# Reordering the first transfers of queries and keys in a transformer block of three attention and feed-forward stages

### What is the reference?

```python
# x: (2, 1024, 128); 16 heads of 64 in attention A; feed-forward width 512
x = x + attn_a(layernorm(x))    # causal, softmax(q k^T / 8) v, then @ Wo + bo
x = x + ffn(layernorm(x))       # relu(x w1 + b1) w2 + b2
x = x + attn_b(layernorm(x))    # one head, W_qk and ALiBi, causal
x = x + ffn(layernorm(x))

def attn_a(x):
    q = einsum('bse,hed->bhsd', x, Wq) + bq[None, :, None, :]
    k = einsum('bse,hed->bhsd', x, Wk) + bk[None, :, None, :]
    v = einsum('bse,hed->bhsd', x, Wv) + bv[None, :, None, :]
    scores = einsum('bhsd,bhtd->bhst', q, k) / sqrt(64)
    scores = where(causal, scores, -inf)
    out = einsum('bhst,bhtd->bhsd', softmax(scores), v)
    return out.transpose(0, 2, 1, 3).reshape(B, S, 16 * 64) @ Wo + bo
```

### Which lines change?

Head 0's transfers of `k_hh` (two) are issued once the two high halves of its keys are written, that of `q_hl`'s upper rows once all four high halves are, and that of its lower rows once all four low halves are; these four count on a semaphore of their own, `first_moved`, and TensorE's maxima of head 0 wait for it alone. `k_l1` of head 0, head 1's keys, `q_hm` of head 0 and head 1's queries follow in that order; TensorE waits for head 0's `k_l1` and `q_hm` after the turn of its maxima, ahead of slot 0. Since head 0 now adds 16 and not 48 to `k_moved[0]` and `q_moved[0]`, the counts waited for on them are 32 less (`moved_by`). ScalarE, ahead of writing over `st_hi` for pair 1, also waits for `first_moved`.

```diff
--- before.py
+++ after.py
@@ -320,6 +320,7 @@
         fourths_ready, kl_zeroed, qm_zeroed = sem("fourths_ready"), sem("kl_zeroed"), sem("qm_zeroed")
 
         piece_full, piece_hi, piece_lo = sem("piece_full"), sem("piece_hi"), sem("piece_lo")
+        first_moved = sem("first_moved")
         k_moved = [sem("k_moved0"), sem("k_moved1")]
         q_moved = [sem("q_moved0"), sem("q_moved1")]
 
@@ -382,6 +383,10 @@
         def late_chunk(u, step=3):
 
             return u - step if u - step in LATE_CHUNKS else None
+
+        def moved_by(v, of_pair=48, ahead=32):
+
+            return of_pair * (v // 2 + 1) - (ahead if v % 2 == 0 else 0)
 
         def unit_heads(m):
 
@@ -431,11 +436,16 @@
             sp.dma_start(b1_sb[:, :], b1.rearrange("(m p) -> p m", p=P), allow_slow_non_contiguous=True).then_inc(small_in, 16)
             sp.dma_start(b2_row[:, :], b2.partition_broadcast(P)).then_inc(small_in, 16)
 
-            sp.wait_ge(piece_lo, 2)
-            move_k(0)
+            sp.wait_ge(piece_hi, 2)
+            sp.dma_start(k_hh[0:DH, 0, :], st_hi[0:DH, 0, :]).then_inc(first_moved, 16)
+            sp.dma_start(k_hh[DH:P, 0, :], st_hi[0:DH, 0, :]).then_inc(first_moved, 16)
+            sp.wait_ge(piece_hi, 4)
+            sp.dma_start(q_hl[0:DH, 0, :], st_hi[0:DH, 1, :]).then_inc(first_moved, 16)
+            sp.wait_ge(piece_lo, 4)
+            sp.dma_start(q_hl[DH:P, 0, :], st_lo[0:DH, 1, :]).then_inc(first_moved, 16)
+            sp.dma_start(k_l1[0:DH, 0, :], st_lo[0:DH, 0, :]).then_inc(k_moved[0], 16)
             move_k(1)
-            sp.wait_ge(piece_lo, 4)
-            move_q(0)
+            sp.dma_start(q_hm[0:DH, 0, :], st_hi[0:DH, 1, :]).then_inc(q_moved[0], 16)
             move_q(1)
             sp.wait_ge(piece_lo, 6)
             move_k(2)
@@ -477,8 +487,8 @@
                     sp.wait_ge(piece_lo, 4 * PAIRS)
                     sp.wait_ge(v_lo_done, VUNITS)
                     for n in range(2):
-                        sp.wait_ge(k_moved[n], 48 * PAIRS)
-                        sp.wait_ge(q_moved[n], 48 * PAIRS)
+                        sp.wait_ge(k_moved[n], moved_by(HEADS - 2 + n))
+                        sp.wait_ge(q_moved[n], moved_by(HEADS - 2 + n))
                     sp.dma_start(wo_raw[:, :, :], Wo.rearrange("(k p) e -> p k e", p=P)).then_inc(late_in, 16)
                     sp.dma_start(w1_raw[:, :], w1).then_inc(late_in, 16)
                     sp.dma_start(w2_raw[:, :, :], w2.rearrange("(m p) e -> p m e", p=P)).then_inc(late_in, 16)
@@ -621,8 +631,8 @@
                     if v < HEADS:
                         if n == 0:
 
-                            pe.wait_ge(k_moved[v % 2], 48 * (v // 2 + 1))
-                            pe.wait_ge(q_moved[v % 2], 48 * (v // 2 + 1))
+                            pe.wait_ge(k_moved[v % 2], moved_by(v))
+                            pe.wait_ge(q_moved[v % 2], moved_by(v))
                         max_tile(v, n)
 
                 def products(step):
@@ -713,8 +723,7 @@
                 pe.wait_ge(piece_lo, (2, 3, 4, 4)[m])
                 values(m, V_BANKS[m])
 
-            pe.wait_ge(k_moved[0], 48)
-            pe.wait_ge(q_moved[0], 48)
+            pe.wait_ge(first_moved, 64)
             pe.wait_ge(inv_done, 2)
             for n in range(QT):
                 max_tile(0, n)
@@ -733,6 +742,8 @@
                     last = nc.tensor.matmul(bank(6)[:, 0:1], wo_first[:, k, :], b_cols[:, 2, k:k + 1], start=(k == 0), stop=(k == OB - 1))
             last.then_inc(bo_full, 1)
             turn_maxima(0)
+            pe.wait_ge(k_moved[0], moved_by(0))
+            pe.wait_ge(q_moved[0], moved_by(0))
             pe.wait_ge(rows_ready, 1)
             pe.wait_ge(tri_ready, 2)
 
@@ -1138,8 +1149,10 @@
                 if half == 0 and pair:
 
                     moved = (k_moved, q_moved)[which]
-                    act.wait_ge(moved[0], 48 * pair)
-                    act.wait_ge(moved[1], 48 * pair)
+                    if pair == 1:
+                        act.wait_ge(first_moved, 64)
+                    for par in range(2):
+                        act.wait_ge(moved[par], moved_by(2 * (pair - 1) + par))
                 nc.scalar.activation(st_hi[:, which, BANK * half:BANK * (half + 1)], bank(src), ACT.Identity,
                                      bias=b_kq[:, which, pair % PP:pair % PP + 1]).then_inc(piece_hi, 1)
 
```

### What does the profiler show before the change?

The page is one execution under the profiler, slowest core; times in us unless marked ns, Lnnn a source line. Parts: engine busy times, 40 slices in busy tenths (PEclk is TensorE's granted clock), DMA queues, the critical chain, the costliest instruction groups (busy, mean ns, idle before and its releaser), DMA issues.

```text
span 577.0 us, 17876 instructions
## 1 busy us (share of the span) xinstructions
PE 528.2 (92%) x6844; PEld 369.8 (64%) x6844; DVE 444.7 (77%) x1383; ACT 468.5 (81%) x923; POOL 455.8 (79%) x446
## 2 busy tenths in 40 slices
PE   4688999899999999999999999997988998788886
PEld 3445666566676667666766667664788795546664
DVE  5588888788888888888888888887776575689822
ACT  3659889889988999899989999889873869473983
POOL 5658899678888888888888888896965956564995
PEclk9989999999999999999999999999989999899999
DMA  9423334232433333423334243358108000000001
GB/s 230 113 56 72 85 86 111 56 94 58 119 84 94 93 76 102 104 74 96 80 104 110 56 121 77 100 141 319 39 38 292 2 3 2 1 1 2 1 20 55
DMA packets 36435, 48.54 MB, mean 84 GB/s; under 512 B 10728, under 2 KB 17792, under 8 KB 36352
## 3 DMA queue, kind: packets, MB, share of 16 engines
q1 hardware_dynamic: 34240, 46.88, 29.6%
q10 hardware_dynamic: 2112, 0.54, 0.4%
HBM read 12.79 MB, written 9.44 MB: 39 GB/s over the span
## 4 chain that ended last, share of the span: by engine, by line
PE 65%; ACT 10%; DVE 9%; issue 8%; POOL 7%; DMA 1%; POOLq 0%; ACTq 0%; DVEq 0%
PE psum L555 9%; PE psum L611 9%; PE psum L612 9%; PE psum L509 6%; PE psum L511 6%; PE psum L510 6%; PE psum L591 5%; PE psum L593 5%; PE psum L592 5%; PE psum L614 2%; ACT xn L1130 2%; ACT p_hl L1202 2%; POOL h_lo L2077 2%; POOL p_hlb L2084 2%; POOL p_hl L2004 2%
## 5 line engine op out<-in xcount | busy, mean ns | idle before, releaser
L2004 POOL TENSOR_TENSOR p_hl<-p,p_hl 128x512 f16<-128x512 f32 x288 | 327.4, 1162 | 54.0 <-ACT p_hl L1202 50.6
L1481 DVE CUSTOM_DVE_ANT_0 max_junk<-psum,mask_s 128x1024 bf16<-128x1024 f32 (+7 forms) x256 | 190.2, 753 | 32.0 <-issue 31.8
L1201 ACT ACTIVATE p<-psum 128x512 f32<-128x512 f32 x288 | 178.2, 619 | 16.4 <-PE psum L614 14.1
L1202 ACT ACTIVATE p_hl<-psum 128x512 f16<-128x512 f32 x288 | 179.6, 624 | 0.0
L591 PE MATMUL psum<-v_all,p_hl 128*128 128x65 f16 x1152 | 125.5, 193 | 1.7 <-POOL p_hl L2004 1.7
L611 PE MATMUL psum<-q_hl,k_hh 128*128 128x512 f16 (+3 forms) x384 | 125.1, 326 | 1.4 <-ACT p_hl L1202 1.4
L592 PE MATMUL psum<-v_all,p_hl 128*128 128x64 f16 x1152 | 125.6, 193 | 0.0
L593 PE MATMUL psum<-v_all,p_hl 128*128 128x65 f16 x1152 | 125.2, 194 | 0.0
L612 PE MATMUL psum<-q_hm,k_l 128*128 128x512 f16 (+3 forms) x384 | 121.8, 326 | 0.0
L591 PEld LDWEIGHTS psum<-v_all,p_hl 128*128 128x128 f16 x1152 | 107.4, 98 | 16.7 <-POOL p_hl L2004 1.8
L592 PEld LDWEIGHTS psum<-v_all,p_hl 128*128 128x128 f16 x1152 | 106.7, 97 | 4.9
(11 more groups left out here) (205 smaller groups left out, 1109.1 us busy)
## 6 DMA issues: line engine op xcount, KB each, us to landing
k_hh<-st_hi SPq DMA_DIRECT2D x64, 128.0 KB, 2.3
o_scratch<-o_sb SPq DMA_DIRECT2D x16, 512.0 KB, 2.6
o_in<-o_scratch SPq DMA_DIRECT2D x4, 2048.0 KB, 10.5
k_l<-st_lo SPq DMA_DIRECT2D x32, 128.0 KB, 2.3
q_hl<-st_hi SPq DMA_DIRECT2D x32, 128.0 KB, 2.3
q_hl<-st_lo SPq DMA_DIRECT2D x32, 128.0 KB, 2.3
q_hm<-st_hi SPq DMA_DIRECT2D x32, 128.0 KB, 2.3
x_sb<-in_L_attn_a_x SPq DMA_DIRECT2D x4, 256.0 KB, 3.7
```

The costliest lines, as they stand in the source:

```text
L1201: nc.scalar.activation(p32[:, ring_at(u, r), :], src, ACT.Exp, scale=SCALE_A).then_inc(exp_done, 1)
L1202: nc.scalar.activation(p_hl[:, u % 2, 0, BANK * r:BANK * (r + 1)], src, ACT.Exp, scale=SCALE_A).then_inc(phi_done, 1)
L1481: nc.vector.tensor_tensor_reduce(out=max_junk[:, n % 2, 0:cols], in0=max_banks(v, j, 0, cols), in1=mask_s[:, S - cols:S], scale=1.0, scala ...
L2004: nc.gpsimd.tensor_tensor(p_hl[:, u % 2, 1, cols], p32[:, ring_at(u, r), :], p_hl[:, u % 2, 0, cols], ALU.subtract)\
```

### How fast was the old version?

| | |
|---|---|
| time, median of 3 runs | 578.79 us (577.55 to 579.03) |
| the profiled execution's own time | 579.0 us |
| its span in the profile | 577.0 us |
| TensorE matmul busy | 528.2 us (92%) |
| ScalarE busy | 468.5 us (81%) |
| GpSimd busy | 455.8 us (79%) |
| VectorE busy | 444.7 us (77%) |
| q_hl, q_hm, k_hh transfers, 128 KB each, issue to landing | 2.3 us (median) |
| 512-column product of a piece or value unit (L509), mean | 382 ns |
| chain that ended last: TensorE's share | 65% |

### What was predicted before the run?

The sync queue was taken to hold TensorE at the start of head 0's maxima, and the value products to set it afterwards. 578.79 - 3.05 = 575.7 us, range 573.8 to 577.9; faster 0.77, within 0.3% 0.19, slower 0.04.

### Faster or slower?

The kernel needs nearly the same time, 0.49% less.

The changed kernel takes 573.37 us (median of 9 runs, 572.20 to 575.97) where the kernel before takes 577.05 in the 9 runs beside it (574.99 to 579.03). The ratio is 0.9951 with a 95% interval of 0.9928 to 0.9975, so it is faster by 0.49%. 0.49% of 577.05 is 2.8 us, and the interval reaches from 1.4 to 4.2 us; the two medians are 3.7 us apart. The profiled execution's own time is 572.20 us, its span 570.4.

The account below looks back on a forecast made before the run.

Parts of the forecast that it names:

- The 3.05 us forecast: Start of head 0's maxima: with the transfers out of the path, it moves from 27.50 to 24.45 us.
- one block moving: Everything behind the start: later slots, 92% TensorE and tied to no absolute time, shift whole, keeping the 3.05 us.
- the way to no gain: Slot 0: longer low clock, or a later ScalarE or GpSimd wait, takes back 2 us or more; time 578.2 us.

### Why was the prediction right, and where it missed?

The kernel takes 573.37 us instead of 577.05, ratio 0.9951 (0.9928 to 0.9975). **The main cause is the order of the transfers in one queue.** TensorE used to start head 0's maxima when `q_hm` of head 0, ninth in the queue behind three transfers of head 1, had landed, at 27.50 us; now it starts at 24.39, directly behind its value products. Moving head 1's keys behind head 0's queries, and nothing else, starts them at 24.97 and gives a ratio of 0.9957 (0.9934 to 0.9979). The forecast was 575.7 us, 573.8 to 577.9, counted from 578.79, the median of the first 3 runs of the kernel before. In more runs that kernel took 577.05, so the measured 573.37 lies below that range as it is written; as a ratio, 0.9947 was forecast and 0.9951 measured.

- **What holds TensorE, and what holds it after.** The prediction said that the queue held it and that the value products would set the start at 24.45 us, with the transfers in by 23.5. The trace has 24.39 and no idle time ahead of it. With the early issue of the high halves undone the start was still 24.28, so it is indeed the value products that set it, and that early issue isn't shown to bring anything (ratio 0.9955 without it). The own semaphore alone, with the old order and gates, started the maxima at 26.25 us and brought 0.5 to 1.1 us at equal mean clock. The 3.05 us forecast were 3.11.
- **The part of it that was luck.** The prediction took the 25.04 us at which `q_hm` was issued for a property of the old order. 0.61 us of it came from the transfer two places ahead, which took 1.21 us to issue instead of 0.60 in that execution. With the old order and gates and only the own semaphore added, no issue took that long and the same `q_hm` went at 24.50. By that the start gives about 2.5 us (an estimate: 3.11 less 0.61), and the profile of the kernel after had no such issue ahead of its start.
- **That a us at the start is a us at the end.** Forecast as one block moving. The distance to the trace of before is 2.4 us at the second piece of slot 0, 2.5 at the turn of head 1's maxima and 2.8 at the last head's scores. Holding the start 4.0 us later than in the changed kernel, by one more wait ahead of it, moved the turn of head 1's maxima by 4.4 us, the last head's scores by 4.6 and the time by 5.6 (ratio to before 1.0048 instead of 0.9951), or by 4.7 and 4.4 at equal mean clock (0.988: 580.45 against 575.77; 0.994: 577.86 against 573.50, 2 or 3 runs each). The excess over 4.0 comes with more half clock. So the 32 slots absorb nothing of a shift.
- **What slot 0 took back.** The prediction named it as the way to no gain: a stretch of half clock at slot 0. It came, but took 0.6 us and not 2. Of 3.0 us at slot 0's first product (34.15 against 37.17), 2.4 were left at its second piece (38.45 against 40.81), since the half clock of 34 to 38 us lay on work alone, where before 0.58 us of it had lain on a wait. That is where the single block didn't hold, and the sum had put it at nothing. At equal mean clock the kernels are 2.3 us (0.988: 575.77 against 578.06) and 2.4 us (0.996 to 0.997: 572.24 against 574.66) apart, though those runs of before were not made beside those of the changed kernel. The ratio's 2.8 us (1.4 to 4.2) is too wide to tell 2.4 from 3.05.
- **The step that missed.** The prediction said that head 1's `k_l`, issued at 23.7, lands at 26.1, behind ScalarE's values (until 26.50), so that ScalarE's wait for it costs nothing. That wait is in the kernel before too, but there the transfer was issued at 22.51. After, it was issued at 23.68, and it ended ScalarE's wait at 27.59, 3.9 us later and not 2.4. ScalarE stood 0.95 us for it. That cost nothing only by a hair: its piece was there at about 28.28 (27.59 plus 0.69, what such a piece takes), when VectorE, in the middle of the maxima, came free at 28.30. The load on the queue isn't the reason. A transfer of 128 KB was issued every 0.64 us, which is 205 GB/s, and the DMA engines moved 210 GB/s with a busy share of 0.90 from 24 to 26 us:

```profile
24.00:26.00 2.00, 2.00 (x16) 1.18 (x14) 0.88 (x2) 2.00 (x6) 2.00 (x2) 1.00 0.90 210
```

  But with TensorE held back, the same row at the same pace (199 GB/s and 0.86 from 24 to 28 us) landed `k_l` 2.3 us after its issue at 23.46, so at about 25.8: there the prediction's 26.1 holds. The late landings come beside the long issues. In four of the six profiles one transfer of the row of twelve took 1.0 to 1.5 us to issue (in one of them a second one 0.93), and in these the transfers of the 1 to 2 us ahead of it, and itself, took 2.7 to 3.8 us to land; in the two without a long issue all twelve landed in 2.2 to 2.5 us. In each of the four a 16 KB packet of the queue that the profile calls "instruction" started within 0.3 us of the first long issue (at 25.32 in the changed kernel's, taking 0.93 us); in the other two it came at 29.4, behind the row. That this packet is the cause isn't tested.
- **The page and the transfer's time.** The Trainium skill, DMA: Bandwidth & Descriptors, section "Anatomy of one DMA", gives about 2.0 us fixed and the bytes at 436 GB/s for a transfer issued by GpSimd, which makes an estimate of 2.3 us for 128 KB. The median of these transfers, issued by the sync engine, agrees (2.3 us), and the 3.8 us of a transfer beside a long issue do not.

The gap of the two profiled spans, 6.6 us, is not the gain: 3.8 us of it arise after the last head's scores, where the profiled execution of before was granted 0.83 (420 to 430 us) and 0.77 (495 to 510 us) of the clock and that of after 1.00.

### What carries over to other kernels?

In a queue that issues one transfer after the other, put what the next product reads ahead of what it doesn't, and give it a semaphore that counts nothing else; look where the waiting engine's own previous work ends, since that is all there is to gain. Read the old start from more than one execution, or take a long issue ahead of it out of the sum: here 0.61 of 3.11 us were one. Then price every wait that moved behind with the slowest landing in the traces (here 3.8 us) beside the median (2.3), since some of the profiled executions met the one and some the other, and follow the shift through the first stage behind it, where a stretch of low clock can take a part of it. When two profiles of nearly equal kernels are compared, take the distance at a landmark ahead of the first stretch of half clock that only one of them met, because spans and single times hold that stretch too. The Trainium skill, DMA: Bandwidth & Descriptors, section "Why a DMA increments its semaphore by 16 and not by 1", adds that two transfers in flight on one semaphore can pass a count that the first has not yet earned, so a wait on a part of a shared count is no way to get the same; no run here shows that.

### What did the runs show of the hardware?

- With TensorE idle for 4.07 us the next products ran at a granted clock of 0.57 (28 to 32 us); after 3.08 us of idle at the same place they ran at 1.00. The four products behind the longer wait, in the kernel whose start was held back, took 1.76 us instead of 0.97, and the runs with the lowest mean clock became 6 of 12 where they were 3 of 35. The Trainium skill, TensorE: Matmul & The Clock Gate, Part 1, says that the gate sets the clock by how busy TensorE has been recently, and this agrees with it. The stretch at slot 0 is less plain: it set in with TensorE busy 1.00 of 35 to 36 us before, and after with 0.85 of 34 to 35, behind 0.38 of 33 to 34.
- The issue of a transfer of 128 KB takes 0.60 us as a rule and now and then 1.0 to 1.5 us (L418 at 25.60 took 1.01), at another transfer in each profile, and in two of six profiles not at all. In the kernel that had the own semaphore but the old order and gates, its absence ahead of the fourth transfer let the maxima start at 26.25 us where 26.8 was expected.
- A row of twelve transfers of 128 KB, one issued every 0.64 us, lands each in 2.2 to 2.5 us in two profiles. In the four with a long issue, the ones issued in the 1 to 2 us ahead of it and the long one itself took 2.7 to 3.8 us, as did a few behind it in one of them. The place in the row doesn't set it: the same transfer took 3.8 us in the changed kernel and 2.3 in the one held back.
